# Graph attention kernel: four row buffers for the table, a separate wait for key and value weights, some loads issued later, and the last padding quarter without work

## The edit

The table has four row buffers, two for the halves of even blocks and two for those of odd ones, each with its own semaphore; an eviction waits for the store of two blocks earlier. TensorE waits only for the key and value weights ahead of the first projection, and for the other weights ahead of the first query. In layer 0 the second part of the input and of the node types is loaded only once the first block is masked. SyncE's two loops over the stores of layer 1 are written out. For the last quarter of the last chunk (`padding`) TensorE and VectorE do nothing but raise the semaphores; this holds for the queries' spread, the keys' transposes, the head sums, the products, the messages, their sums and the adds. ScalarE's work for that quarter stays.

```diff
+def padding(ch, q):
+    return isinstance(ch.turn, int) and ch.c == NCH - 1 and q == NQ - 1
...
-        node_sems["table_out"] = [sem(f"table_out_{i}") for i in range(2)]
+        node_sems["table_out"] = [sem(f"table_out_{i}") for i in range(4)]
...
-        rows = sb("rows", [P, 2, ET, 2, D])
+        rows = sb("rows", [P, 4, ET, 2, D])
...
-        loads = 3 + 1 + 2 * H
+        loads = 1 + 1 + 2 * H
...
+        def slot(b, i):
+            return b % 2 * 2 + i
+
+        def stores(b, i):
+            return 16 * (l * ((NBLK + 1 - b % 2) // 2) + b // 2)
+
+        def typed(g, b, i):
+            return rows[:, slot(b, i), :, :, g * HP:(g + 1) * HP].rearrange("p t k f -> p k t f")
...
-                for w, a in ((wk, Wk), (wv, Wv), (wq, Wq)):
-                    sp.dma_start(w[:, :, :], a[l].rearrange("t k n -> k t n")).then_inc(s["w_in"], 16)
+                for w, a in ((wk, Wk), (wv, Wv)):
+                    sp.dma_start(w[:, :, :], a[l].rearrange("t k n -> k t n")).then_inc(s["wkv_in"], 16)
+                sp.dma_start(wq[:, :, :], Wq[l].rearrange("t k n -> k t n")).then_inc(s["w_in"], 16)
...
-                                     rows[:, i, :, :, :].rearrange("p t k f -> p (t k f)")).then_inc(s["table_out"][i], 16)
+                                     rows[:, slot(b, i), :, :, :].rearrange("p t k f -> p (t k f)")).then_inc(s["table_out"][slot(b, i)], 16)
...
                 if prep:
+                    sp.wait_ge(s["masked"], NT)
                     prep.load_x(sp, 1)
                     prep.load_ntype(sp, 1)
...
-                    with sp.Fori(0, QB) as b:
-                        store(b, True)
-                    with sp.Fori(QB, NBLK) as b:
-                        store(b, False)
+                    for b in range(NBLK):
+                        store(b, b < QB)
...
-                        if g == 1 and blocks(b) > 0:
-                            dve.wait_ge(s["table_out"][i], blocks(b) * 16)
-                        v.tensor_copy(typed(g, i), made(g)).then_inc(s["evac_dve"], 1)
+                        if g == 1:
+                            wait(dve, s["table_out"][slot(b, i)], stores(b, i))
+                        v.tensor_copy(typed(g, b, i), made(g)).then_inc(s["evac_dve"], 1)
...
                 if l == 0:
-                    pe.wait_ge(s["w_in"], 16 * loads * (l + 1))
+                    pe.wait_ge(s["wkv_in"], 32)
...
                 def query(b, i):
+                    if i == 0 and b == 0:
+                        pe.wait_ge(s["w_in"], 16 * loads * (l + 1))
...
-                    pe.wait_ge(s["w_in"], 16 * loads * (l + 1))
+                    pe.wait_ge(s["wkv_in"], 32 * (l + 1))
...
-                        if g == 0 and blocks(b) > 0:
-                            act.wait_ge(s["table_out"][i], blocks(b) * 16)
-                        a.activation(typed(g, i), made(g), ACT.Copy).then_inc(s["evac_act"], 1)
+                        if g == 0:
+                            wait(act, s["table_out"][slot(b, i)], stores(b, i))
+                        a.activation(typed(g, b, i), made(g), ACT.Copy).then_inc(s["evac_act"], 1)
...
+                    if padding(ch, q):
+                        pe.wait_ge(s["q_spread"], ch.quarters(q) - 1)
+                        pe.nop(nofuse=True).then_inc(s["q_spread"], 1)
+                        return
                     for k in range(QT):
                         last = t_.matmul(qe_ps[q % 2][:, k * TE:(k + 1) * TE], qw[ch.par][:, q * QT + k, :], spread[q % 2][:, k, :], start=True, stop=True)
...
-                                         start=(j == 0), stop=(j == CT - 1))
+                                         start=(j == 0), stop=(j == CT - 1 or (j == CT - 1 - QT and padding(ch, NQ - 1))))
...
+                    if padding(ch, q):
+                        dve.nop(nofuse=True).then_inc(s["added"], 1)
+                        return
                     v.tensor_tensor(acc[:, bass.ds(at[j], TE)], acc[:, bass.ds(at[j], TE)], ag_ps[q % 2][:, k * TE:(k + 1) * TE], ALU.add).then_inc(s["added"], 1)
...
```

More of the change, by code:

```diff
@@ L163, in hgt_kernel @@
         node_sems = {n: sem(n) for n in (
-            "w_in", "bd_zero", "bd_scaled", "masked", "tables_kv", "kvq_done", "kv_sb", "q_sb", "tables_mm", "evac_act",
+            "w_in", "wkv_in", "bd_zero", "bd_scaled", "masked", "tables_kv", "kvq_done", "kv_sb", "q_sb", "tables_mm", "evac_act",
             "evac_dve", "query_out", "acc_zero", "wa_in", "neg_exp", "gates", "wa_scaled", "x_scaled", "cols_masked", "mixed", "x_new")}
-        node_sems["table_out"] = [sem(f"table_out_{i}") for i in range(2)]
+        node_sems["table_out"] = [sem(f"table_out_{i}") for i in range(4)]
         edge_sems = edge_semaphores(sem)
@@ L478, in blocks @@
             return l * NBLK + b
-        def typed(g, i):
-            return rows[:, i, :, :, g * HP:(g + 1) * HP].rearrange("p t k f -> p k t f")
+        def slot(b, i):
[4 more added lines that the diff above has]
+            return rows[:, slot(b, i), :, :, g * HP:(g + 1) * HP].rearrange("p t k f -> p k t f")
         def made(g):
@@ L526, in _ @@
                 else:
-                    with sp.Fori(0, QB) as b:
-                        store(b, True)
-                    with sp.Fori(QB, NBLK) as b:
-                        store(b, False)
+                    for b in range(NBLK):
+                        store(b, b < QB)
                 sp.wait_ge(s["query_out"], (l + 1) * QB * 16)
-                for i in range(2):
-                    sp.wait_ge(s["table_out"][i], (l + 1) * NBLK * 16)
+                for b in range(NBLK - 2, NBLK):
+                    for i in range(2):
+                        sp.wait_ge(s["table_out"][slot(b, i)], stores(b, i) + 16)
             @block.gpsimd
@@ L916, in body @@
                     for q in range(NQ):
-                        if isinstance(ch.turn, int) and ch.c == NCH - 1 and q == NQ - 1:
+                        if padding(ch, q):
                             continue
@@ L1037, in turn_keys @@
                 def turn_keys(ch, q, first):
-                    last = isinstance(ch.turn, int) and ch.c == NCH - 1 and q == NQ - 1
-                    missing = (l + last) if ch.tri == (NCH - 1) % 3 and q == NQ - 1 else 0
-                    pe.wait_ge(s["rows_in"][ch.tri][q], (ch.use3 + 1 - missing) * (16 * QT))
+                    if not padding(ch, q):
+                        missing = l if ch.tri == (NCH - 1) % 3 and q == NQ - 1 else 0
+                        pe.wait_ge(s["rows_in"][ch.tri][q], (ch.use3 + 1 - missing) * (16 * QT))
                     if not first:
                         pe.wait_ge(s["products"], ch.quarters(q) - 2)
+                    if padding(ch, q):
+                        pe.wait_ge(s["keys_t"], ch.quarters(q) - 1)
+                        pe.nop(nofuse=True).then_inc(s["keys_t"], 1)
+                        return
                     for k in range(QT):
@@ L1049, in sum_heads @@
                     pe.wait_ge(s["products"], ch.quarters(q))
+                    if padding(ch, q):
+                        pe.wait_ge(s["scores"], ch.quarters(q) - 1)
+                        pe.nop(nofuse=True).then_inc(s["scores"], 1)
+                        return
                     for k in range(QT):
@@ L1063, in sum_messages @@
                         pe.wait_ge(s["added"], done)
+                    if padding(ch, q):
+                        pe.wait_ge(s["summed"], ch.quarters(q) - 1)
+                        pe.nop(nofuse=True).then_inc(s["summed"], 1)
+                        return
                     for k in range(QT):
@@ L1170, in product @@
                     wait(dve, s["scores"], ch.quarters(q) - 2)
+                    if padding(ch, q):
+                        dve.wait_ge(s["products"], ch.quarters(q) - 1)
+                        dve.nop(nofuse=True).then_inc(s["products"], 1)
+                        return
                     v.tensor_tensor(prod[q % 2][:, :], kt_ps[q % 2][:, :], qe[q % 2][:, :], ALU.mult).then_inc(s["products"], 1)
@@ L1177, in message @@
                     wait(dve, s["summed"], was)
+                    if padding(ch, q):
+                        dve.wait_ge(s["messages"], ch.quarters(q) - 1)
+                        dve.nop(nofuse=True).then_inc(s["messages"], 1)
+                        return
                     v.tensor_tensor(msg[:, q * QT:(q + 1) * QT, :].rearrange("p k (h d) -> p k h d", h=H),
```

## The program it belongs to

```python
def hgt_layer(x, ntype, src, dst, etype, Wk, Wq, Wv, Wa, pri, Watt, Wmsg, skip):
    n = x.shape[0]                                    # 6250 nodes, 128 features, 8 heads of 16
    k = typed_linear(x, ntype, Wk).reshape(n, H, HD)  # one of 3 weights by node type; q and v alike
    k_e, q_e, v_e = (k[src], q[dst], v[src])          # 206250 edges, sorted by dst, 6 edge types
    for t in range(ET):
        m = (etype == t)[:, None, None]
        kw = kw + jnp.where(m, jnp.einsum('ehd,hdo->eho', k_e, Watt[:, t]), 0.0)
        mv = mv + jnp.where(m, jnp.einsum('ehd,hdo->eho', v_e, Wmsg[:, t]), 0.0)
    a = jnp.sum(kw * q_e, axis=-1) * pri.T[etype] / SQRT_D
    attn = softmax of a over the edges of one dst
    h = jax.ops.segment_sum((mv * attn[:, :, None]).reshape(-1, H * HD), dst, num_segments=n)
    h = typed_linear(h, ntype, Wa)
    alpha = jax.nn.sigmoid(skip)[ntype][:, None]
    return h * alpha + x * (1.0 - alpha)
# two layers, then
x = _layernorm(x + h, axis=-1)
```

## The kernel as it stood

| | |
|---|---|
| time, median of 3 runs | 4589.82 us (4589.75 to 4593.08) |
| profiled execution: own time | 4587.13 us |
| profiled execution: span in the trace | 4585.4 us |
| mean granted TensorE clock | 0.929 |
| busy over the span: PE, DVE, ACT, POOL | 82%, 77%, 69%, 68% |
| table stage, layer 0 / layer 1 | about 14 to 191 us / about 2265 to 2440 us |
| first projection (L690) in the trace | starts at 14.41 us |
| stretch 140 to 155 us: PE busy, DMA share, GB/s | 9.22 us, 0.94, 350 |
| stretch 170 to 185 us: PE busy, DMA share, GB/s | 11.19 us, 0.68, 274 |
| store of one row buffer, issue to landing | 3.4 us (median of 100) |

### Its profile

The page is one execution under the profiler, slowest core; times in us unless marked ns, Lnnn a source line. Parts: engine busy times, 40 slices in busy tenths (PEclk is TensorE's granted clock), DMA queues, the critical chain, the costliest instruction groups (busy, mean ns, idle before and its releaser), DMA issues. The chain is left out here.

```text
span 4585.4 us, 126477 instructions
## 1 busy us (share of the span) xinstructions
PE 3738.6 (82%) x28362; PEld 3380.0 (74%) x28362; DVE 3523.3 (77%) x12416; ACT 3171.4 (69%) x7476; POOL 3121.9 (68%) x3300
## 2 busy tenths in 40 slices
PE   8787877877887888888798888887888878888887
PEld 6677777777777777777677777777777777777777
DVE  6677777777777777777777777777777777777787
ACT  3377777777777777777534777777777777777774
POOL 0277777777777777777304777777777777777773
PEclk9899999999999999999899999999999999899998
DMA  8776666666666666666367666666666666666662
GB/s 274 256 208 189 197 198 194 194 197 194 194 201 200 194 191 197 190 198 198 112 242 228 194 192 199 198 198 192 196 197 190 197 198 192 195 196 193 196 199 65
DMA packets 743322, 897.60 MB, mean 196 GB/s; under 512 B 120594, under 2 KB 598608, under 8 KB 742353
## 3 DMA queue, kind: packets, MB, share of 16 engines
q0 software_dynamic: 154752, 422.78, 32.6%
q1 hardware_dynamic: 576561, 459.69, 32.5%
q10 hardware_dynamic: 11040, 4.56, 0.4%
HBM read 795.21 MB, written 91.36 MB: 193 GB/s over the span
## 5 line engine op out<-in xcount | busy, mean ns | idle before, releaser
L923 POOL DMA_INDIRECT edge_kv<-kv_table,edge_ix x3224 | 3068.1, 952 | 1055.9 <-issue 915.9
L1065 PE MATMUL bank<-edge_onehot,edge_msg 128*128 128x128 f32 x6464 | 947.1, 300 | 197.3 <-DVE edge_msg L1178 194.1
L1187 DVE TENSOR_TENSOR acc<-acc,bank 128x128 f32 x3232 | 919.8, 285 | 205.0 <-PE bank L1070 76.4
L950 ACT ACTIVATE edge_dist<-ramp,edge_ix 128x128 bf16<-128x128 f32 x3232 | 1021.0, 388 | 0.0
L1065 PEld LDWEIGHTS bank<-edge_onehot,edge_msg 128*128 128x128 f32 x6464 | 849.9, 209 | 226.1 <-DVE acc L1187 105.7
L1034 PE MATMUL bank<-edge_spread,edge_qw 128*128 128x128 f32 x6464 | 912.5, 287 | 7.2 <-ACT edge_spread L964 5.8
L1052 PE MATMUL bank<-edge_prod,head_sum 128*128 128x128 f32 x6464 | 911.7, 292 | 0.3
L976 ACT ACTIVATE edge_qe<-bank 128x512 f32<-128x512 f32 x808 | 475.6, 589 | 597.2 <-PE bank L1034 583.0
L1034 PEld LDWEIGHTS bank<-edge_spread,edge_qw 128*128 128x128 f32 x6464 | 825.3, 200 | 25.6 <-ACT edge_spread L964 6.9
L1052 PEld LDWEIGHTS bank<-edge_prod,head_sum 128*128 128x128 f32 x6464 | 816.1, 202 | 17.9 <-DVE edge_prod L1171 0.7
L1044 PE MATMUL bank<-ident,edge_kv 128*128 128x128 f32 x3232 | 520.8, 286 | 229.6 <-DMA edge_kv<-kv_table,edge_ix 228.6
(11 more groups left out here) (152 smaller groups left out, 3454.3 us busy)
## 6 DMA issues: line engine op xcount, KB each, us to landing
edge_qw<-queries SPq DMA_DIRECT2D x3232, 64.0 KB
edge_pl<-places SPq DMA_DIRECT2D x202, 512.0 KB
kv_table<-tab_rows SPq DMA_DIRECT2D x100, 768.0 KB, 3.4
edge_kv<-kv_table,edge_ix POOLq DMA_INDIRECT x3224
edge_em<-edge_masks SPq DMA_DIRECT2D x202, 192.5 KB
queries<-edge_kv ACTq DMA_DIRECT2D x34, 128.0 KB, 2.5
edge_tm<-tile_masks SPq DMA_DIRECT2D x202, 4.0 KB
acc<-in_x SPq DMA_DIRECT2D x6, 512.0 KB, 5.7
```

Source lines behind the costliest of these rows:

```text
L923: pool.indirect_dma_start(kv[ch.tri][:, j, :], None, table[:, :], bass.IndirectOffsetOnAxis(ap=ix[ch.tri][:, j:j + 1], axis=0)).then_inc(s ...
L950: last = a.activation(dist[q % 2][:, k, :], ramp[:, :], ACT.Abs, bias=rel[:, j:j + 1], scale=-1.0)
L1065: last = t_.matmul(ag_ps[q % 2][:, k * TE:(k + 1) * TE], msg[:, q * QT + k, :], onehot[ch.par][:, q * QT + k, :], start=True, stop=True)
L1187: v.tensor_tensor(acc[:, bass.ds(at[j], TE)], acc[:, bass.ds(at[j], TE)], ag_ps[q % 2][:, k * TE:(k + 1) * TE], ALU.add).then_inc(s["added ...
```

## On the chip

The edit saved 0.59% of the run time.

| | before | after |
|---|---|---|
| time, median of 6 runs | 4589.94 us (4589.57 to 4593.08) | 4563.33 us (4560.98 to 4565.71) |
| ratio | | 0.9941 (95% interval 0.9931 to 0.9951) |
| profiled execution: own time / span | 4587.13 / 4585.4 us | 4563.27 / 4561.5 us |
| mean granted TensorE clock over the span | 0.929 | 0.928 |
| projection of the last block of layer 0 evicted (tab_kv_t) | 179.44 us | 156.07 us |

The kernel is faster by 0.6%, 26.6 us between the medians and 23.9 us between the two profiled executions. Where these 23.9 us lie is read from the start of the same instructions in both traces: layer 0's tables, up to the first gather, took 23.7 us less; layer 0's edge stage 2.6 us more (2073.2 and 2075.8 us); layer 1's tables 1.8 us less (178.2 and 176.4 us); layer 1's edge stage 1.2 us less; the last stage 0.1 us more. So the result is a result of layer 0's table stage.

What follows compares the result with a forecast made beforehand. TensorE was taken to bound the table stages; the edge pipeline, most of the time, stays nearly unchanged. Gains of 10 + 3 + 6 + 1 = 20 us gave 4570 us, set to 4571 us for layer 0's drain; range 4561 to 4582 us.

Steps and rivals of the forecast that it cites:

- Row buffers, layer 0: Layer 0's table stage: two more buffers per engine pair remove 10 of TensorE's 16.7 us of waits behind late stores.
- One block of slack, about 7 us, set against the longest store wait of 7.5 us: Layer 0's table stage: slack as much as the longest store wait, so nearly all of TensorE's 16.7 us waits should go.
- Row buffers, layer 1: Layer 1's table stage: TensorE's one wait of 2.6 us behind a store goes, 3 us with the clock it costs.
- Padding: End of each layer's edge stage: last four adds, part of a message and matmul work go, 3 us a layer, 6 us.
- Start: Before the first projection: awaiting key and value weights alone gives nothing; holding later loads lands Wa perhaps 1 us earlier.
- The strongest way to the other side: Layer 0's tables: held loads delay first stores, DMA queue bounds, 10 to 15 us longer, 4597 us; slower by over 0.2%: 0.04.

## Afterwards

### Why the prediction was right, and which terms of it were off

The forecast was 4571 us in a range of 4561 to 4582 us; 4563.33 us was measured. The direction, the range and the main mechanism held: TensorE's stops behind late stores in layer 0 went away. The sum was 10 us for the row buffers in layer 0, 3 us for those in layer 1, 6 us for the padding and 1 us for the start. The first was far too small, the second a little too large, and the last two gave nothing that was measured. That 20 us came as near as it did to the 26.6 us measured is in part luck, since the terms missed in opposite directions.

**The main cause.** In layer 0's table stage TensorE, the bound of the stage, stopped when ScalarE and VectorE could not evict because the row buffer's last store (768 KB) had not landed, and ran at half clock behind each of three longer stops. With four row buffers alone (and layer 1's stores written out), everything else as before, the kernel took 4563.5 us; with everything else of the change and two buffers, 4589.2 us against 4590.1 us before. The first gather of layer 0 moved from 192.5 to 168.8 us.

**Row buffers, layer 0: forecast 10 us, measured 23.7 us.** This is the term that was mis-sized, in two steps. First, the waits of TensorE behind late stores were 16.7 us, and only 10 were counted, for fear that the mask store's bytes and the drain of up to four open stores would keep the rest. They did not: the waits fell to 2.5 us, and the time from the last block's projection to the first gather even went from 13.0 to 12.7 us. The forecast also put the worst waits where the edge masks are stored; only one of the three long ones, 5.8 us, stood there, and the stops of 2.9 and 3.7 us had ended 96 and 27 us before that store was issued. Second, the clock was priced for layer 1 and forgotten for layer 0, where the stops are. The stretches behind the three stops showed 0.57, 0.57 and 0.60 before the change, which is about 9.7 us of work at full clock. Three idle times put into the changed kernel by extra ScalarE work, with no store late, showed that this is a cost of idling as such: 13.7 us of waits made the stage 21.5 us longer and the kernel 21.0 us (4584.3 against 4563.3). The Trainium skill, "TensorE: Matmul & The Clock Gate", section "HAM oscillation — how this bites in real kernels", describes a like chain, a wait for a DMA after which TensorE starts again at its cold clock. The traces agree: 31 matmuls in the 8 us behind a stop, at a clock of 0.57, and 68 in the same 8 us without the stop.

**One block of slack, about 7 us, set against the longest store wait of 7.5 us: held.** With three buffers, half a block, the kernel took 4569.3 us (ratio 0.9946), and one stop of 2.8 us stayed, behind the mask store. With two buffers and that store moved to the end, the step over its block fell from 11.0 to 5.3 us, but the later blocks waited again, the masks landed last, and nothing was gained in the whole (ratio 1.0001).

**Row buffers, layer 1: forecast 3 us, measured 1.8 us** between the two traces, for the one wait of 2.6 us that was there; between its first and last block this stage had run at the same pace before (153.9 and 153.8 us).

**Padding: forecast 6 us, not measurable.** The step that failed is that the last four adds of a layer go with 1.75 us, and with them part of a message and of the matmuls, 3 us a layer: left out alone, the padding's work gave a ratio of 0.9997 (0.9987 to 1.0007). The adds and the message did go, but VectorE's first add then stood behind 1.53 us of idle time that it had not had, so the stretch from the messages to the end of layer 1 fell from 10.11 to 9.80 us. The profile names that idle time only as issue. A reading is that the branch for the padding waits on VectorE for the message before it, and with that what its queue used to prepare under the last message now comes behind it; that was argued and not tested. The two edge stages as a whole, 2072.5 to 2076.7 us in the traces of the kernel before, of the changed kernel and of four kernels with parts of the change or with idle times put in, differ by more than the padding could give, and the 2.6 us that layer 0's lost between the first two traces is within that.

**Start: that awaiting the key and value weights alone gives nothing held.** The first projection started at 14.41 and at 14.44 us. The 1 us for the earlier landing of Wa was not there: its load took 3.5 us after its issue in place of 3.9, but was issued 0.4 us later, and ScalarE went on at 12.48 us where it had at 12.44 us.

**The strongest way to the other side,** that held loads would push the first stores back and the queue would bound layer 0, did not come: the first row store was issued at 21.92 us, where it had been at 21.77 us.

### What to carry to other kernels

Price a stop of TensorE by its idle time and by the low clock behind it: look at the granted clock in the stretch after each stop, not at the busy share, which stays high there. Where bursts from other transfers share a queue with the stores that free the buffers, two more buffers (768 KB each here) took the stops away, while moving the largest burst to the end only moved its cost. At the end of a pipeline, work left out is worth what the next instruction's start moves, not its own duration.

### What the runs showed of the hardware that was not expected

- Stops of 2.9 us (near 43 us, before the change) and of 2.8 us (three buffers) were followed by a low clock, 0.57 over 8 us and 0.68 over a stretch of 10 us that holds the stop. Even shorter ones were: behind 2.1 us (the changed kernel with two buffers, near 44 us) and behind 1.7 and 1.5 us (two buffers with the mask store moved to the end, near 44 and 167 us) the lower level came about 2 us after TensorE had started again, and stayed for 3 to 4 us. A wait of 1.6 us in the changed kernel (near 140 us) and one of 1.5 us before the change (near 173 us) left the clock at 1.00. So the length of a stop alone does not tell whether the clock falls, and a stop is not free because it is short.
- The DMA queue moved 366 to 411 GB/s in the changed kernel's stretches from 112 to 155 us, though the median store took longer from issue to landing (6.0 us in place of 3.9 us up to 195 us). That is not a faster queue: before the change it moved 397 GB/s from 40 to 44 us, while TensorE stood still for most of the time. What the change took away are the stretches behind the stops in which it had less to move (255 GB/s at a DMA share of 0.72 from 112 to 120 us, where 379 GB/s at 1.04 came after).
